# Attention masks: the first pair's positive neighbours computed by GpSimd instead of VectorE

## The edit

GpSimd gets a new function that makes `C` of the first pair as the integer difference maskT − miss, on the same 128x512 int32 words. VectorE's XOR is left out for pair 0 and stays for pairs 1 to 3. The new semaphore `c0_done` counts the first pairs; `c_done` now counts three pairs per item. In a step GpSimd does it ahead of the power for item z.

```diff
+            def cmp0_B(b, par):
+                if b and b[0] in ATT:
+                    pool.wait_ge(S["miss_done"], PAIRS * (att_item(*b) - 1) + 1)
+                    g.tensor_tensor(words(C[:, par, 0:PAIR]), words(maskT[:, 0:PAIR]), words(miss[:, par, 0:PAIR]),
+                                    ALU.subtract).then_inc(S["c0_done"], 1)
...
             def step(z, a, b, m, f, e, half):
                 if e and e[0] == MEAN:
                     add_F(e, half)
+                cmp0_B(b, 1 - half)
                 rstd_F(f)
                 rstd_A(z)
                 beta_A(z)
...
             rstd_A((0, 0))
             rstd_A((0, 1))
+            cmp0_B((0, 0), 0)
             rstd_A((0, 2))
...
                 js = slice(k * PAIR, k * PAIR + PAIR)
+                if k == 0:
+                    return
                 dve.wait_ge(S["miss_done"], PAIRS * (att_item(*b) - 1) + k + 1)
                 v.tensor_tensor(words(C[:, par, js]), words(miss[:, par, js]), words(maskT[:, js]), ALU.bitwise_xor)\
                     .then_inc(S["c_done"], 1)
...
                         if i == 0 and j % PAIR == 0:
-                            pe.wait_ge(S["c_done"], PAIRS * (att_item(*m) - 1) + j // PAIR + 1)
+                            if j == 0:
+                                pe.wait_ge(S["c0_done"], att_item(*m))
+                            else:
+                                pe.wait_ge(S["c_done"], (PAIRS - 1) * (att_item(*m) - 1) + j // PAIR)
```

## The program it belongs to

```python
h = jnp.matmul(input, W)
s1 = jnp.einsum('bnf,f->bn', h, a1)
s2 = jnp.einsum('bnf,f->bn', h, a2)
e = s1[:, :, None] + s2[:, None, :]
e = jnp.where(e > 0, e, 0.2 * e)
attention = jax.nn.softmax(jnp.where(adj[None] > 0, e, NEG_INF), axis=-1)
h_prime = jnp.matmul(attention, h)      # layer 0: elu, layer 3: relu
```

## Baseline

| | before |
|---|---|
| median of 3 runs | 498.16 us (497.93 to 498.97) |
| the profiled execution, its span | 498.3 us, 496.4 us |
| busy: VectorE, TensorE, ScalarE, GpSimd | 434.3, 431.9, 327.1, 130.9 us |
| TensorE idle until VectorE's XOR (L488), whole span | 24.2 us, 25 times |
| VectorE idle until ScalarE's `below` (L921), whole span | 7.0 us, 9 times |
| ScalarE idle before the square (L855) until `cent`, 57 to 158 us | 1.1 us, 5 times |
| ScalarE idle before the square (L855) until `cent`, 388 to 460 us | 0.9 us, 4 times |
| from one `h` (L410) of VectorE to the next, layer 0 | 73.75 to 89.68 us |

### Profiler output for the unedited kernel

One profiled execution on the slowest core, in us unless ns is written; L12 is line 12 of the kernel. 1 busy time (PEld: TensorE's weight loads), 2 busy tenths in 40 slices (PEclk: granted clock), 3 DMA queues, 4 the chain that ended last, 5 costly groups with the idle time before them and its releaser, 6 DMA issues. The chain is left out here.

```text
span 496.4 us, 21808 instructions
## 1 busy us (share of the span) xinstructions
PE 431.9 (87%) x9888; PEld 416.4 (84%) x9888; DVE 434.3 (87%) x797; ACT 327.1 (66%) x734; POOL 130.9 (26%) x138
## 2 busy tenths in 40 slices
PE   2858889888999997888498999999969988988996
PEld 2648889888988987888498999999969888988996
DVE  5878999999997768889879999999889899999793
ACT  2485797888985454556657666773485778777761
POOL 3104120222113256556134222112320222013000
PEclk9757999999999999999788999999987999999999
DMA  6630112122122222421111001111220223214212
GB/s 225 254 123 3 46 47 66 26 66 66 47 47 46 47 45 45 81 51 26 21 24 22 15 11 22 24 22 24 66 65 6 64 68 82 51 48 110 87 46 66
DMA packets 12155, 28.55 MB, mean 58 GB/s; under 512 B 2080, under 2 KB 2592, under 8 KB 11552
## 3 DMA queue, kind: packets, MB, share of 16 engines
q0 software_dynamic: 5616, 10.23, 12.1%
q1 hardware_dynamic: 6160, 16.95, 9.7%
q10 hardware_dynamic: 288, 0.00, 0.0%
HBM read 14.78 MB, written 2.16 MB: 34 GB/s over the span
## 5 line engine op out<-in xcount | busy, mean ns | idle before, releaser
L1164 PE MATMUL acc<-top,hits 128*128 128x65 bf16 x1024 | 193.0, 195 | 24.2 <-DVE hits L488 24.2
L1164 PE MATMUL acc<-rest,hits 128*128 128x65 bf16 x1024 | 193.0, 196 | 0.0
L1167 PE MATMUL acc<-low,hits 128*128 128x65 bf16 x1024 | 192.8, 194 | 0.0
L1167 PE MATMUL acc<-rest,hits 128*128 128x65 bf16 x1024 | 192.8, 195 | 0.0
L1167 PE MATMUL acc<-top,hits 128*128 128x65 bf16 x1024 | 192.7, 194 | 0.0
L1164 PE MATMUL acc<-low,hits 128*128 128x65 bf16 x1024 | 192.7, 194 | 0.0
L921 ACT ACTIVATE below<-s1bc,hp 128x1024 int8<-128x1024 f32 x128 | 142.6, 1141 | 5.5 <-issue 3.0
L1172 PE MATMUL acc<-rest,maskT 128*128 128x64 bf16 (+1 forms) x1024 | 140.6, 208 | 0.0
L1172 PE MATMUL acc<-low,maskT 128*128 128x64 bf16 (+1 forms) x1024 | 140.6, 207 | 0.0
L1164 PEld LDWEIGHTS acc<-top,hits 128*128 128x128 fp8e4 x1024 | 100.5, 98 | 27.6 <-DVE hits L488 27.4
L1164 PEld LDWEIGHTS acc<-rest,hits 128*128 128x128 fp8e4 x1024 | 100.3, 98 | 1.0
(11 more groups left out here) (144 smaller groups left out, 996.9 us busy)
## 6 DMA issues: line engine op xcount, KB each, us to landing
s1bc<-s_rows SPq DMA_DIRECT2D x16, 512.0 KB, 3.8
x<-dx POOLq DMA_DIRECT2D x31, 256.0 KB, 3.5
hits<-in_adj SPq DMA_DIRECT2D x4, 1024.0 KB, 8.0
x<-betas POOLq DMA_DIRECT2D x8, 256.0 KB, 3.4
out_x<-x SPq DMA_DIRECT2D x7, 256.0 KB, 4.2
x<-in_x SPq DMA_DIRECT2D x1, 1280.0 KB, 7.1
x<-in_x SPq DMA_DIRECT2D x3, 256.0 KB, 2.7
s_rows<-s1row SPq DMA_DIRECT2D x16, 4.0 KB
```

The source lines that it names most:

```text
L1164: mm(acc[:, c, o:o + V], C[:, par, j, rowt], cuts[s_][:, j, 0:V], start=(j == 0 and s_ == 0), stop=False)
L1167: last = mm(acc[:, c, o + V:o + VQ], miss[:, par, j, rowt], cuts[s_][:, j, V:VQ], start=False, stop=(j == T - 1 and s_ == 2))
```

## Forecast, written ahead of the run

VectorE looked like the limit, with ScalarE's and TensorE's chain close behind. About 0.25 us in each of 13 inner steps, 3.3 us, plus 0.7 us in the last batch gave 4.0 us saved: 494.2 us, range 491.0 to 498.0.

## Timing with the edit

The kernel now needs 2.5% more time.

The changed kernel takes 513.64 us (median of 4 runs, 508.96 to 517.06); the kernel before took 498.45 us (497.93 to 498.97, 4 runs). The ratio is 1.025, with a 95% interval of 1.020 to 1.030: slower. The profiled execution took 508.96 us, with a span of 507.1 us against 496.4 us, and it is the fastest of the four.

What follows compares the result with a forecast made beforehand.

Steps and rivals of the forecast that it cites:

- What sets the period: Attention loop of 15.9 us per batch: VectorE looks like the limit, but after the gain ScalarE and TensorE set the period.
- ScalarE's chain of signs: ScalarE's tight order in each attention step: projected row from TensorE, sign, square, signs, eviction, signs; VectorE delays it once, 0.25 us.
- the 0.25 us wait before the square: ScalarE's square waits for VectorE's centred input; removing this wait gains about 0.25 us in each of 13 inner steps, 3.3 us.
- The rest of the saving: What remains of VectorE's 0.69 us XOR per batch turns into a longer VectorE wait for ScalarE's last signs, 0.63 us in layer 3.
- The wait for the exponents: VectorE's scaling behind the removed XOR must await the exponents, so it starts some 0.3 us earlier, not 0.69.
- GpSimd's time is small beside its idle: GpSimd's integer difference, estimated 1 to 2 us, ends long before the variance arrives or TensorE wants the first pair.
- The other side: GpSimd and VectorE contend for SBUF, stretching VectorE's scaling: 0.4 us more in each of 15 steps, 504 us; slower chance 0.09.

## Review

### Why the prediction was wrong

The main cause: VectorE's next operation with two SBUF inputs stood still until GpSimd's integer difference had ended. The difference lasts 1.27 us. In most steps it held the squared factors (`vq`), which took 1.01 us instead of 0.16 us and ended 0.03 us after it; in four it held the first product behind them (`top`), which took 1.70 us instead of 0.70 us. Per step the change gave VectorE 0.61 us back (the spacing of the XOR), took 0.37 us by a wait for the exponents and 0.85 us by the hold, which leaves about 0.6 us; the period rose from 15.93 to 16.50 us. With the difference taken out, and the first pair's mask filled once at the start in its place, the kernel took 494.64 us and the period was 15.65 us; with a difference added to the kernel before, on scratch tiles, it took 517.41 us. The kernel before took 500.29 us beside these two.

- **What sets the period.** The prediction said that VectorE is not the only limit, and that ScalarE's chain of signs lets only the 0.25 us wait before the square be won. That held for the move of the XOR alone: without the difference the square no longer waited in any inner step, the period fell by 0.28 us where 0.69 us of VectorE's work had gone, and the profiled span fell by 3.7 us (496.4 to 492.7), against 4.0 us forecast for the whole change. That this kernel's 494.64 us lie so near the 494.2 us of the forecast is in part luck: beside it the kernel before took 500.29 us, not 498.16. The rest of the saving was to turn into a longer wait of VectorE for the last signs; that wait stayed at 0.63 us in layer 3.
- **The wait for the exponents.** It was expected that the scaling could start only some 0.3 us earlier than before. Without the difference it waits 0.37 us for the exponents and starts 1.05 us after the first AND instead of 1.33, so 0.28 us earlier. Right.
- **GpSimd's time is small beside its idle.** This is the step that failed. The 1.27 us of the difference were inside the estimate of 1 to 2 us, and TensorE waited for one of the 16 only, for 0.4 us, but they were priced as GpSimd's alone and stood in the sum with nothing. They are VectorE's too: 0.85 us of each step.
- **The other side.** Contention was named as the strongest way to a slower kernel, with 0.4 us per step and 504 us, and slower got a chance of 0.09. The mechanism was this one. The 0.4 us were worked out from no row, and the size was short twice: 0.57 us per step, and the clock of TensorE on top.
- **The clock was not in the sum.** TensorE's idle time in a step of layer 0 rose from 1.27 to 1.79 us (15.9 less 14.63 busy, 16.5 less 14.71). Its longest wait, for the last pair's XOR, stayed as it was, 0.90 us in layer 0 and 1.50 us in layer 3 (the prediction took 1.5 us for both); the shorter ones grew. In three of the steps after, the granted clock then fell to 0.5 (1.2 GHz) for some 3 us, and those steps lasted 1.3 to 1.5 us longer, 4.3 us in all. With the delay made by VectorE itself (an XOR of 0.55 us more per step in the kernel before, nothing new on GpSimd) such dips came in two steps and the kernel took 511.26 us; with the difference taken out no inner step had one. So they follow from VectorE's delay. The other executions of the changed kernel, up to 517.06 us, had a mean clock down to 0.934 against 0.952 in the profiled one; more such dips fit that, but those executions have no trace.

The trace of the kernel before had the evidence. Its only large GpSimd operations with two inputs stand at the start. VectorE's timeline there:

```profile
41.79 1.52 DVE L410 SCALAR_TENSOR_TENSOR h<-cent,rstd 128x512 f32<-128x512 f32 x1 [1.44 <-POOL rstd L316]
```

GpSimd's timeline there:

```profile
41.72 1.04 POOL L367 TENSOR_TENSOR base<-par_rows,some 128x512 f32<-128x512 f32 x1
42.84 1.59 POOL L369 TENSOR_TENSOR base<-base,par_rows 128x512 f32<-128x512 f32 x1
```

The same `h` lasts 0.69 us in every attention step. Here it starts 0.07 us after GpSimd's product, lasts 1.52 us, 0.83 us more, and ends 0.55 us after the product. GpSimd's second operation, begun while `h` still ran, lasts 1.59 us and ends 1.12 us after `h`, so the 1.6 us hold some 0.5 us of waiting. The prediction used the 1.6 us as GpSimd's price and did not look at what VectorE did beside it.

The Trainium skill, SBUF — State Buffer, sections SBUF: two separate sides and Who interferes with whom, says that a VectorE instruction with two SBUF inputs contends with a GpSimd instruction that reads SBUF, and that whichever starts first has the shared interface for its whole length while the other is fully blocked. Every operation that the difference held is of that kind, and the traces agree in both directions: `vq` ended 0.02 to 0.03 us after the difference, `top` 0.56 us after it, and behind a VectorE XOR that came first the difference lasted 1.77 us instead of 1.27. By the second of these sections a VectorE instruction with one SBUF input outside the two-port modes would not be held. The traces agree here too: in the kernel with half the difference VectorE's row sum of x, one input from SBUF, ran beside the difference, and both kept their usual lengths. VectorE's timeline and GpSimd's:

```profile
34.24 0.67 DVE L398 TENSOR_REDUCE lnsum<-x 128x8 f32<-128x512 f32 x1
```

```profile
34.54 0.72 POOL L321 TENSOR_TENSOR hits<-maskT,hits 128x256 int32<-128x256 int32 x1
```

### What to carry to other kernels

Work moved from a busy VectorE to an idle GpSimd is free only if VectorE isn't held while GpSimd does it. An estimate of the loss per step is what GpSimd's instruction lasts less what it saves on VectorE. With the difference of 1.27 us and 0.61 us saved it gives 0.66 us, and 0.57 were measured; with half the difference 0.11 and 0.03; with a difference that saves nothing 1.27 and 1.07. Before forecasting such a move, look in the trace for a place where both engines already work at once and see whether either is longer than its usual self. A bound on the gain from another engine's chain can be right and still say nothing about a new cost: here 0.28 us per step could be won, against 0.25 forecast, and the hold of 0.85 us took more than that.

### What the runs showed of the hardware

- The hold goes both ways, and the held operation does nearly all of its work behind the other. VectorE's `vq`, 0.16 us of work, ended 0.02 to 0.03 us after GpSimd's difference, and `top`, 0.70 us of work, 0.56 us after it; when VectorE's XOR came first, it kept its 0.69 us and GpSimd's difference grew from 1.27 to 1.77 us.
- It doesn't need common tiles: scratch buffers of GpSimd's own gave the same hold.
- GpSimd's power of the variance, 2.05 us on 128x8 values, holds nobody. In the kernel after it ran from 88.29 to 90.34 us, and the XOR at 88.84 us and the AND at 89.56 us, both with two SBUF inputs, lasted 0.69 us each. Here the trace differs from what the Trainium skill says in SBUF — State Buffer, section Who interferes with whom, by which a GpSimd instruction that reads SBUF blocks for its whole length; the measurement decides, and what makes this one different was not tried.
- The same power is itself held at its start. It lasts 1.67 us where VectorE is idle and where a reduce with one SBUF input runs beside it (at 239.39 us of the kernel after, the reduce from 239.24 us for 1.06 us), 2.05 us when it starts 0.16 us after the start of an AND, and 2.61 us when it starts 0.15 us after the start of an operation of 1.23 us with two inputs (at 353.75 us).
- One VectorE operation with a single tensor input was longer beside GpSimd as well: in the kernel before, `z` (a tensor_scalar on 128x8 values) took 0.68 us at 44.34 us instead of 0.23 and ended 0.03 us after a GpSimd copy of 128x512. What sets it apart from the row sum, which was not held, was not tried.
- A delay of some 0.55 us per step cost 11 to 15 us instead of the 9 us that 16 steps make of it, and TensorE's clock dips are in it: 4.3 us of the 10.7 us in the profiled execution after.
